# A stacked adaLN model on one core: order of the set-up and of the last sums

## What was changed

Set-up: VectorE makes the low parts of z's and of the flat weights as soon as the high parts are there, then that of the first batch's rows, and only then multiplies the taps' weights. TensorE's four modulation row products move from slot -6 to slot -4, behind z's products and ahead of the flat product. ScalarE's copies of them and the normalisation of the second batch move behind the leave of the flat product in slot -4. VectorE's gates move from slot -4 to the end of slot -3. GpSimd's set-up moves from slot -7 to behind slot -6. Last stage: the own rows' products of batches 0 and 1 come first, behind a wait for the experts' stores, and each later one two batches ahead.

```diff
--- before.py
+++ after.py
@@ -254,14 +254,6 @@
             pool.wait_ge(S["set_pool"], 1)
 
             def body(s, b, c, between=None):
-                if s == -7:
-                    pool.wait_ge(S["w_in2"], 16 * 6)
-                    for i in range(2):
-                        ins = g_.tensor_scalar(wo[:, i, :], wo[:, i, :], norm_w[:, i:i + 1], None, ALU.mult)
-                    ins.then_inc(S["set_pool"], 1)
-                    for i in range(2):
-                        ins = g_.tensor_tensor(diag_d[:, i, :], ident[:], d_bc[:, i * P:i * P + P], ALU.mult)
-                    ins.then_inc(S["set_diag"], 1)
                 t = s - 1
                 if chunk(t) and t % NC in (1, 2):
                     wait(pool, "s_state", n_y(t))
@@ -320,8 +312,19 @@
                     wait(pool, "l1_xn", g)
                     g_.tensor_tensor(rs1[:], ve1[:], half_neg[:], ALU.pow).then_inc(S["l1_rs"], 1)
 
+            def set_up():
+                pool.wait_ge(S["w_in2"], 16 * 6)
+                for i in range(2):
+                    ins = g_.tensor_scalar(wo[:, i, :], wo[:, i, :], norm_w[:, i:i + 1], None, ALU.mult)
+                ins.then_inc(S["set_pool"], 1)
+                for i in range(2):
+                    ins = g_.tensor_tensor(diag_d[:, i, :], ident[:], d_bc[:, i * P:i * P + P], ALU.mult)
+                ins.then_inc(S["set_diag"], 1)
+
             def body_then(s, b, c, between=None):
                 body(s, b, c)
+                if s == -6:
+                    set_up()
                 if between:
                     between()
 
@@ -382,10 +385,6 @@
                     for j in range(NTAP):
                         wait(act, "w_mul", j + 1)
                         ac.activation(wc_hi[:, j, :], cw[:, j, :], ACT.Copy).then_inc(S["w_hi"], 1)
-                    act.wait_ge(S["c_row_mm"], 1)
-                    for h, at in enumerate((4, 5, 6, 2)):
-                        ac.activation(mrow[:, h // 2, 3 * (h % 2):3 * (h % 2) + 3, :].rearrange("b k d -> b (k d)"), bank[at][0:NB, 0:3 * D],
-                                      ACT.Copy).then_inc(S["c_row"], 1)
                 if front and c == 0:
                     for i in range(NC):
                         z_leaves(f, i)
@@ -443,6 +442,12 @@
                     ac.activation(dtl[:], dte[:], ACT.Ln, bias=1.0).then_inc(S["d_ln"], 1)
                 if front and c == 0:
                     flat_leaves(f)
+                if s == -4:
+                    normed(1)
+                    act.wait_ge(S["c_row_mm"], 1)
+                    for h, at in enumerate((4, 5, 6, 2)):
+                        ac.activation(mrow[:, h // 2, 3 * (h % 2):3 * (h % 2) + 3, :].rearrange("b k d -> b (k d)"), bank[at][0:NB, 0:3 * D],
+                                      ACT.Copy).then_inc(S["c_row"], 1)
                 if front and c == 2:
                     wait(act, "s_tap", (NTAP - 1) * (f + 1))
                     ac.activation(xc[:, f % 2, 0, :], xc[:, f % 2, 0, :], ACT.Silu, bias=conv_b[:, 0:1]).then_inc(S["x_tap"], 1)
@@ -460,7 +465,7 @@
                     wait(act, "s_rr", t - 1)
                     wait(act, "s_ss", t)
                     ac.activation(ysq[:], yz[:, t % 2, 0:DI + 1], ACT.Square, scale=1.0 / 16, accum_out=ss[:, t % 2, :]).then_inc(S["s_ss"], 1)
-                if b + 3 < min(3, NB) and c == 3:
+                if b + 3 in (0, 2) and c == 3:
                     normed(b + 3)
 
             return body
@@ -488,30 +493,11 @@
                     cols = bank[7][:, 0:32].rearrange("p (i b) -> p i b", i=4)
                     v.tensor_scalar(mod[:, 0, 1::3, :], cols[:, 1::2, :], 1.0, None, ALU.add)
                     v.tensor_copy(mod[:, 0, 0::3, :], cols[:, 0::2, :]).then_inc(S["c_mod"], 1)
-                if s == -6:
-                    dve.wait_ge(S["w_in0"], 64)
-                    dve.wait_ge(S["w_in1"], 32)
-                    for j in range(NTAP):
-                        v.tensor_tensor(cw[:, j, :], cw[:, j, :], wx[:, P:], ALU.mult).then_inc(S["w_mul"], 1)
-                    dve.wait_ge(S["w_hi"], 2)
-                    v.tensor_tensor(wz_lo[:], wz[:], wz_hi[:].bitcast(F32), ALU.subtract).then_inc(S["w_lo"], 1)
-                    v.tensor_tensor(wx_lo[:], wx[:, 0:P], wx_hi[:].bitcast(F32), ALU.subtract).then_inc(S["w_lo"], 1)
                 if s == -4:
                     dve.wait_ge(S["w_mul"], NTAP)
                     for j in range(NTAP):
                         dve.wait_ge(S["w_hi"], j + 3)
                         v.tensor_tensor(wc_lo[:, j, :], cw[:, j, :], wc_hi[:, j, :].bitcast(F32), ALU.subtract).then_inc(S["w_lo"], 1)
-                    dve.wait_ge(S["c_row"], 4)
-                    gates = mrow[:, :, 2::3, :]
-                    step(v.tensor_scalar(sign, gates, 0.0, 2.0, ALU.is_ge, ALU.mult))
-                    step(v.tensor_scalar(size, gates, -1.0, None, ALU.mult))
-                    step(v.tensor_tensor(size, size, gates, ALU.max))
-                    step(v.tensor_scalar(size, size, 0.25, None, ALU.max))
-                    step(v.scalar_tensor_tensor(out=gates, in0=sign, scalar=1.0, in1=size, op0=ALU.subtract, op1=ALU.mult))
-                    v.scalar_tensor_tensor(out=rk[:, RES_G, :], in0=mrow[:, 0, 1, :], scalar=1.0, in1=mrow[:, 0, 2, :], op0=ALU.add, op1=ALU.mult)
-                    v.tensor_tensor(rk[:, RES_B, :], mrow[:, 0, 0, :], mrow[:, 0, 2, :], ALU.mult)
-                    v.tensor_copy(rk[:, GA0:GB0 + 1, :], mrow[:, 0, 2::3, :])
-                    v.tensor_copy(rk[:, GA1:GB1 + 1, :], mrow[:, 1, 2::3, :]).then_inc(S["c_rk"], 1)
                 if s == -3:
                     dve.wait_ge(S["c_mm"], 2)
                     cols = bank[3][:, 0:32].rearrange("p (i b) -> p i b", i=4)
@@ -670,11 +656,32 @@
                     wait(dve, "l2_ag", t + 1)
                     wait(dve, "l2_rs", t)
                     v.tensor_scalar(ve2[:], mv2[:, t % 2, 1:2], EPS, None, ALU.add).then_inc(S["l2_ve"], 1)
+                if s == -6:
+                    dve.wait_ge(S["w_in0"], 64)
+                    dve.wait_ge(S["w_hi"], 2)
+                    v.tensor_tensor(wz_lo[:], wz[:], wz_hi[:].bitcast(F32), ALU.subtract).then_inc(S["w_lo"], 1)
+                    v.tensor_tensor(wx_lo[:], wx[:, 0:P], wx_hi[:].bitcast(F32), ALU.subtract).then_inc(S["w_lo"], 1)
                 if 0 <= g < NB and c == 2:
                     wait(dve, "f_ev", ring["h", g, 0] + 1)
                     if g >= 2:
                         wait(dve, "f_mm", ring["conv", g - 2, 3] + 1)
                     v.tensor_tensor(h_lo[:, g % 2, 3:3 + SEQ], h_new[:], h_hi[:, g % 2, 3:3 + SEQ].bitcast(F32), ALU.subtract).then_inc(S["h_lo"], 1)
+                if s == -6:
+                    dve.wait_ge(S["w_in1"], 32)
+                    for j in range(NTAP):
+                        v.tensor_tensor(cw[:, j, :], cw[:, j, :], wx[:, P:], ALU.mult).then_inc(S["w_mul"], 1)
+                if s == -3:
+                    dve.wait_ge(S["c_row"], 4)
+                    gates = mrow[:, :, 2::3, :]
+                    step(v.tensor_scalar(sign, gates, 0.0, 2.0, ALU.is_ge, ALU.mult))
+                    step(v.tensor_scalar(size, gates, -1.0, None, ALU.mult))
+                    step(v.tensor_tensor(size, size, gates, ALU.max))
+                    step(v.tensor_scalar(size, size, 0.25, None, ALU.max))
+                    step(v.scalar_tensor_tensor(out=gates, in0=sign, scalar=1.0, in1=size, op0=ALU.subtract, op1=ALU.mult))
+                    v.scalar_tensor_tensor(out=rk[:, RES_G, :], in0=mrow[:, 0, 1, :], scalar=1.0, in1=mrow[:, 0, 2, :], op0=ALU.add, op1=ALU.mult)
+                    v.tensor_tensor(rk[:, RES_B, :], mrow[:, 0, 0, :], mrow[:, 0, 2, :], ALU.mult)
+                    v.tensor_copy(rk[:, GA0:GB0 + 1, :], mrow[:, 0, 2::3, :])
+                    v.tensor_copy(rk[:, GA1:GB1 + 1, :], mrow[:, 1, 2::3, :]).then_inc(S["c_rk"], 1)
                 if 3 <= gl < NB and c == 2:
                     wait(dve, "l1_rs", gl + 1)
                     wait(dve, "l1_xn", gl)
@@ -779,6 +786,11 @@
                 if front and c == 0:
                     z(f, 2)
                     z(f, 3)
+                if s == -4:
+                    for h, at in enumerate((4, 5, 6, 2)):
+                        mm = t_.matmul(bank[at][0:NB, 0:3 * D], cu[:, (h // 2) * NB:(h // 2 + 1) * NB], wmod[:, h // 2, 3 * (h % 2) * D:3 * (h % 2 + 1) * D],
+                                       start=True, stop=True)
+                    mm.then_inc(S["c_row_mm"], 1)
                 if 0 <= g < NB and c == 2:
                     n = ring["h", g, 0]
                     wait(pe, "f_ev", n - 1)
@@ -790,10 +802,6 @@
                     pe.wait_ge(S["c_in1"], 16)
                     for n, i in enumerate((0, 1, 3, 4)):
                         t_.matmul(bank[3][:, n * NB:n * NB + NB], wmod[:, 1, i * D:(i + 1) * D], cu[:, NB:2 * NB], start=True, stop=True)
-                    for h, at in enumerate((4, 5, 6, 2)):
```

(22 more changed lines are left out.)

## The program it belongs to

```python
mod = (_silu(L0_c) @ L0_wmod).reshape(8, 6, 1, -1)
sa, ca, ga, sb, cb, gb = (mod[:, i] for i in range(6))
ga = (2 * (ga >= 0) - 1) * jnp.maximum(jnp.abs(ga), 0.25)   # gb likewise
h = _layernorm(x) * (1 + ca) + sa
x = x + ga * mixer(h)
# inside the mixer
zxbcdt = h @ in_proj_w.T
z, xBC, dt = jnp.split(zxbcdt, [256, 256 + 512], axis=-1)
dt = softplus(dt + dt_bias); xBC = silu(causal_conv(xBC, conv_w, 4 taps) + conv_b)
...
# the end of layer 1's expert layer: h + sum of the two chosen experts, normed
return _layer_norm(tgt + tgt2, gamma, beta)     # then x + gb * that
```

## Where the time went without the edit

| | us |
|---|---|
| measured, median of 3 (lowest, highest) | 588.34 (587.13, 589.12) |
| profiled execution: time, span | 587.35, 585.5 |
| busy: PE, DVE, ACT, POOL | 523.9, 448.2, 338.1, 286.1 |
| share of PE and DVE in the chain that ended last | 70%, 15% |
| mean granted TensorE clock | 0.955 |
| chain, last stage: the experts' last store to `results` lands, its first load lands | 547.4, 551.4 |

### Its profile

How to read it: one execution, slowest core, us unless ns; L and a number is a source line. 1 busy time by engine, 2 the same in 40 slices (tenths; PEclk the granted TensorE clock), 3 DMA queues, 4 the chain that set the end, 5 groups by cost and what they waited for, 6 DMA issues and landing times.

```text
span 585.5 us, 13809 instructions
## 1 busy us (share of the span) xinstructions
PE 523.9 (89%) x3457; PEld 440.2 (75%) x3457; DVE 448.2 (77%) x1657; ACT 338.1 (58%) x917; POOL 286.1 (49%) x348
## 2 busy tenths in 40 slices
PE   4779999999999999988999999735999999999492
PEld 3468888888888888765777778625999999999240
DVE  2767889999998888986899999973666666666077
ACT  4758586767777674534656655412656565655144
POOL 2233444535363524420166666772766666666143
PEclk9879999999999999999999999956999999999697
DMA  8399999999000000003711111112222222221673
GB/s 274 111 274 162 174 185 174 167 170 198 7 20 2 18 2 20 19 2 126 226 39 38 39 39 39 48 54 53 68 69 70 70 71 71 69 69 55 167 175 109
DMA packets 76395, 54.79 MB, mean 94 GB/s; under 512 B 10524, under 2 KB 69408, under 8 KB 76184
## 3 DMA queue, kind: packets, MB, share of 16 engines
q1 hardware_dynamic: 70352, 43.39, 37.9%
q0 software_dynamic: 4320, 8.99, 4.6%
q10 hardware_dynamic: 1640, 1.45, 0.7%
HBM read 40.62 MB, written 31.58 MB: 123 GB/s over the span
## 4 chain that ended last, share of the span: by engine, by line
PE 70%; DVE 15%; issue 6%; ACT 4%; DMA 3%; POOL 2%; SPq 0%; DVEq 0%; ACTq 0%; POOLq 0%
PE bank L1869 12%; PE bank L1887 11%; PE bank L703 5%; PE bank L705 5%; PE bank L704 5%; PE bank L821 4%; PE bank L818 3%; PE bank L750 2%; PE bank L842 2%; PE bank L761 2%; PE bank L828 2%; DVE nmx L1501 2%; PE bank L1754 2%; PE bank L813 2%; PE bank L1738 2%
## 5 line engine op out<-in xcount | busy, mean ns | idle before, releaser
L1333 POOL DMA_INDIRECT results<-arena x71 | 75.9, 1070 | 54.2 <-ACT arena L1432 49.7
L1869 PE MATMUL bank<-front,arena 128*128 128x128 f32 x568 | 78.3, 282 | 1.0 <-issue 0.3
L1293 POOL DMA_INDIRECT queue<-arena,pos x64 | 63.0, 984 | 29.0 <-issue 13.8
L1887 PE MATMUL bank<-h_all,front 128*128 x568 | 75.2, 275 | 0.1
L301 POOL TENSOR_TENSOR arena<-arena,half_neg 128x1 f32<-128x1 f32 x32 | 17.6, 549 | 115.5 <-ACT arena L462 115.5
L1869 PEld LDWEIGHTS bank<-front,arena 128*128 128x128 f32 x568 | 70.6, 195 | 4.1 <-issue 2.9
L1887 PEld LDWEIGHTS bank<-h_all,front 128*128 128x128 f32 x568 | 69.1, 192 | 0.3 <-issue 0.3
L1651 DVE COPY arena<-arena 128x516 f32 x71 | 35.8, 505 | 42.4 <-PE bank L1869 35.5
L1426 ACT ACTIVATE front<-bank 128x128 f32<-128x128 f32 x71 | 19.7, 277 | 54.1 <-PE bank L1860 53.7
L703 PE MATMUL bank<-h_hi,wc_hi 128*128 128x512 f32 x96 | 45.0, 469 | 3.0 <-ACT arena L456 3.0
L1664 DVE TENSOR_SCALAR front<-bank,arena 128x128 f32<-128x128 f32 x142 | 42.8, 343 | 4.7 <-PE bank L1869 4.4
(11 more groups left out here) (284 smaller groups left out, 1446.0 us busy)
## 6 DMA issues: line engine op xcount, KB each, us to landing
queue<-in_pad_rows SPq DMA_DIRECT2D x8, 2178.0 KB, 34.7
arena<-queue SPq DMA_DIRECT2D x71, 66.0 KB, 1.9
rows<-mod_rows SPq DMA_DIRECT2D x8, 384.0 KB, 6.0
x_keep<-x SPq DMA_DIRECT2D x8, 256.0 KB, 2.7
arena<-in_w SPq DMA_DIRECT2D x1, 2048.0 KB, 8.8
h_all<-in_w SPq DMA_DIRECT2D x1, 2048.0 KB, 8.1
h_all<-results SPq DMA_DIRECT2D x8, 256.0 KB, 4.7
arena<-results SPq DMA_DIRECT2D x8, 256.0 KB, 5.3
```

Of the source, the lines that this page charges most:

```text
L1293: pool.indirect_dma_start(k.queue, bass.IndirectOffsetOnAxis(ap=pos[:, s, i, c0 + j:c0 + j + 1], axis=0), row[:, s * NC + c0 + j, i, :], N ...
L1333: pool.indirect_dma_start(k.results, bass.IndirectOffsetOnAxis(ap=xg[:, c, D:D + 1].bitcast(I32), axis=0), yw[:, c, :], None).then_inc(S[f ...
L1869: mm = t_.matmul(bank[(2 if g < NG // 2 else 6) + p][:, g * P:g * P + P], wc[:, p, g * P:g * P + P], xt[:, p, :], start=True, stop=True)
L1887: mm = t_.matmul(bank[4 + p][:, 0:D], ht[:, p, g * P:g * P + P], w2[:, e, g, :], start=(g == 0), stop=(g == NG - 1))
```

## A guess before measuring

TensorE was taken as nearly full from 41.6 us and as pacing VectorE until the last stage's third batch. 588.3 - 2.9 (last stage) + 0.5 (set-up) = about 586.0 us, 8 times in 10 between 584.0 and 588.0.

## Measured

New time over old: 1.0062, so slower.

The changed kernel takes 590.89 us (median of 14 runs, 589.51 to 594.92) against 587.35 us for the kernel before (median of 14, 585.5 to 589.38). The ratio is 1.0062, with a 95% interval of 1.0044 to 1.008: it is slower by 0.6%, or 3.5 us. The profiled execution of the changed kernel took 592.73 us, 1.8 us above its median; its span is 590.9 us.

A forecast was written before the change was run, and what follows sets the result against it.

The forecast's parts named there:

- Step 1: Set-up: GpSimd gets the modulation rows at about 36 us, decay matrix's product at 41.60 moves 0.3 us earlier to 1.7 later.
- Step 2: After the decay product: TensorE nearly full from 41.6 us, so a shift there should reach the end; no clock loss priced.
- Step 3: Set-up: rows at 38 us or later, TensorE stalls 3 us or more, last stage gives 2; about 589.5 us; slower 0.08.
- Step 4: Set-up: z starts about 3 us earlier, most given back before the activation that releases TensorE at 31.64 us.
- Step 5: Last stage: own rows fill idle time, 2.08 us, earlier clock about 1 us, bank reuse may return 0.2; term -2.9 us.

## Review

### Why the prediction was wrong

The prediction was 586.0 us, in a range of 584.0 to 588.0, and faster; the kernel took 590.9 us against 587.4 us before. It started from 588.3 us, the median of three runs, which more runs put 1.0 us lower. The two places of the change were right. Both were priced too well, and the larger error was in the set-up: its term was 0.5 us slower, and with the new set-up alone the kernel took 592.1 us, 4.4 us more than before (5.2 us by the ratio).

**The main cause.** The modulation rows reach GpSimd 9.8 us later (30.8 instead of 21.0 us after the first matmul). GpSimd works in program order and has the third batch's power behind two products with these rows; VectorE has the decay matrix behind what it makes of that power; and TensorE has everything else behind the product that reads the decay matrix. So that product moved from 33.9 to 36.6 us, TensorE idled for 2.2 us, and the granted clock fell to 0.50 for the next 6.4 us. With the power moved ahead of the rows' products, and the rest of the change kept, the stall and the low clock went and the kernel took 586.5 us. With only the rows made late in the kernel before, it took 594.5 us, with the same product at the same 36.6 us. The Trainium skill, page "PSUM — Partial Sum Buffer", section "Engine vs sequencer instructions", says that the queues of ScalarE, VectorE and GpSimd are strictly first in, first out. The trace agrees: VectorE sat idle for 6.69 us in front of the decay matrix, and for the last 2.8 us of that its input from TensorE was ready.

**Step 1, the late rows: the mechanism was right, the size was a little low.** The prediction named this chain and put the stall's product between 0.3 us earlier and 1.7 us later, with the rows at about 36 us. They came at 38.9 us and the product 2.7 us later; in the profile of the new set-up alone it was 1.7 us later. The rows were late because the copies wait for the flat product to leave, and that product waits for the moved row products: these took 5.04 us, nearly as much as in the old place (5.28 us), so ScalarE stood idle for 2.24 us and copied at 27.8 us instead of 17.2 us. Then came the gates, done at 33.1 us, and 5.8 us through DRAM. In the two other kernels with this set-up the row products took 4.1 and 3.7 us, and the rows came at 29.8 and 29.1 us from the first matmul instead of 30.8.

**Step 2, the clock behind the stall: missing, and this is the step that failed.** The prediction took a shift at the decay product as the whole cost. But the idle time also took the clock. Between the decay product and the next batch's flat product the changed kernel needs 4.7 us and the kernel before 3.0 us, and by the mixer's last scan it is 4.9 us behind (249.78 against 244.88 us from the first matmul), not 2.7 us. The new set-up alone shows it more plainly: a shift of 1.7 us, at the edge of what had been allowed, then 9.1 us at 0.50, and 5.1 us behind at the same scan. The Trainium skill, page "TensorE: Matmul & The Clock Gate", section "HAM oscillation — how this bites in real kernels", says that waits in the middle of a kernel can throttle TensorE again, so that what follows starts cold. The trace agrees, with 6.4 us at 0.50 behind 2.20 us of idle time.

**Step 3, the strongest way to the other side: close to what happened.** It was the rows at 38 us or later, with a stall of 3 us or more and 2 us from the last stage, priced at 589.5 us; a slower kernel had been given 8 chances in 100. The rows came at 38.9 us, TensorE idled for 2.2 us and the product came 2.7 us late, and the last stage gave 1.8 us. What lacked in 589.5 was the clock behind the stall.

**Step 4, the gain of an earlier z: given back, as said.** z started 3.3 us earlier, counted from the first matmul. The convolution product that ScalarE releases shows no gain that can be told from the spread: it came at 23.6 to 25.0 us in the three profiles with the new set-up and at 24.0 to 25.4 us in the four with the old. Where nothing waited for the rows, the decay product came at 32.3 us; with the old set-up it came at 32.1, 33.9 and 34.2 us in three profiles.

**Step 5, the last stage: 2.9 us predicted, 1.8 us found.** Counted from the last expert's result, the first sum did come 2.8 us earlier (9.8 instead of 12.6 us), the idle time before the load was filled, and the low clock moved into it. But the reuse of banks two batches ahead, put at 0.2 us, took about 0.9 us: TensorE asks for a bank that ScalarE has not yet normed (waits of 0.65 and 0.67 us), and the products of the batch that VectorE needs stand behind that. With the new last stage alone the kernel took 585.9 us, 1.9 us faster. With only the first two batches' own rows early the waits were gone and it took 584.2 us, 2.5 us faster than the kernel before in its own comparison (586.6 us).

The sum by these sizes: 4.9 us lost until the end of the mixer, less 1.8 us, is 3.1 us; 3.5 us were measured. The fit is closer than the profiles allow: at the mixer's last scan the three with the old set-up differ by 2.2 us (243.0, 244.9 and 245.1 us). The timed runs of the two parts give 4.4 less 1.9, or 2.5 us by the medians and 3.3 us by the ratios.

### What to carry to other kernels

Before a producer is moved later, follow its result through every in-order queue that holds a wait for it, also where the waiting instruction is off the critical path: what stands behind it may not be. Price a new stall of TensorE with the clock that it can lose, not only with its length. And work that is moved into idle time should be only as much as the idle time holds; taking more of it early asks for buffers that are still in use.

### What was not expected of the hardware

The clock fell behind quite short gaps, and not behind every gap of the same length. Behind idle times of 2.20, 2.44 and 3.15 us at the decay product, 6.4, 9.1 and 9.2 us ran at 0.50. With the old set-up TensorE also idles for 3.0 us some 7 to 10 us ahead of that product, in front of the first batch's later convolution products. In the kernel before, 5.9 us ran at 0.50 behind this (from 31.64 to 37.50 us); in the one with the last stage alone, whose set-up is the same, everything up to the decay product ran at 1.00 (from 31.57 to 38.90 us). And one stretch without any difference in the kernel's order ran at different clocks: the start of layer 1, in the kernel before and in the one with only the first two batches' own rows early (windows of each, from 270 to 280 us: busy time of PE, PEld, DVE, ACT and POOL, then PEclk, DMA share, GB/s).
```profile
270.00:280.00 10.00, 9.27 (x59) 7.26 (x60) 7.53 (x26) 3.50 (x8) 0.66 (x2) 1.00 0.68 237
```
```profile
270.00:280.00 10.00, 9.56 (x53) 7.54 (x54) 6.24 (x21) 2.28 (x5) 0.21 (x1) 0.83 0.71 246
```
In both, TensorE had idled for 1.82 us at 270 us, for the same wait. Around that, from the mixer's last scan to the last long wait of the attention, the second one took 1.7 us longer (132.6 against 130.9 us). The seven profiles fall in two groups there: 130.9 to 131.0 us in the three kernels with the old last stage, 132.6 us in the four with a new one, though the instructions of this stretch are the same. That the new last stage causes it is not shown, and the timed runs speak against it: alone it was 1.9 us faster, with no room for 1.7 us lost elsewhere. The 132.6 us of the changed kernel's profile may be a good part of why it lies 1.8 us above the kernel's median. So a difference of under 2 us between two profiles of this kernel needs the timed runs, or a look at that stretch, before it is put down to a change.
